# Four changes of order in a graph-network kernel: range reduction on TensorE, earlier transposes in strip 0, a later score transpose, and a copy ahead of a layer norm

## What was changed

Four edits. In phase 2, ACT copies the sums of strip s (`sums(s)`) before it makes the hidden activations of strip s-1 (`hidden(s - 1)`); formerly it was after. The transpose of the first scores F1 stands on PE at the start of strip 3 of phase x, formerly strip 2. The maximum over the partitions for the two scales is made by a PE transpose, a DVE maximum over one row, a PE product with a row of ones, and a DVE copy; formerly it was one instruction of POOL. In strip 0 the transposes of pairs 2 and 3 stand ahead of the first products, and so on by one step.

```diff
@@ -34,7 +34,7 @@
 LATE_PACE = [2, 2] + [1] * 12 + [0, 0]
 COMBINED = {2: (6,), 3: (7,), 4: (8,), 6: (9,), 7: (10,), 8: (11,), 10: (12,), 11: (13,)}
 EXPS_AT = (4, 4)
-F1_STRIP = 2
+F1_STRIP = 3
 HOOKS_B = (9, 11, 14)
 HOOKS_1 = (10, 14, 19)
 BANKS_A = ((2, 3), (4, 5))
@@ -88,7 +88,7 @@
 
 SEMAPHORES = """
...
-ranges_made ranges_all scales_made rx_high rxx_high rx_ready rxx_ready var_made rstd_made h_made f1_done f1_ps f1t_made scores_made
+ranges_made range_t ranges_top ranges_all scales_made rx_high rxx_high rx_ready rxx_ready var_made rstd_made h_made f1_done f1_ps f1t_made scores_made
...
@@ -224,6 +224,7 @@
         NETS = GH32[:, 2048:4096].rearrange("p (l n) -> p l n", n=512)
         ROWS = ST16[:].rearrange("p i c -> p (i c)").bitcast(F32).rearrange("p (k d) -> p k d", d=D)
         BG, BM, A1R, ONES = (ROWS[:, k, :] for k in range(4))
+        ROW1 = ST16[0:1, 1, :].bitcast(F32)[:, 0:D]
         FT = ST16[0:T].rearrange("p i c -> p (i c)").bitcast(F32)[:, 0:D]
         F1T = T4[:, 0, 0:T]
         EVx = EV[:, 0:1024].rearrange("p (b n) -> p b n", n=512)
@@ -494,6 +495,7 @@
                 for q in range(2):
                     g.did(pool.memset(CO[:, 3 * q + k:3 * q + k + 1], 1.0 / VS / LO ** k))
             g.did(pool.memset(COL[:, ONE:ONE + 1], 1.0))
+            g.did(pool.memset(ROW1, 1.0))
             g.did(pool.memset(COL[:, MH:MH + 1], -0.5))
             g.did(pool.memset(COL[:, TINY:TINY + 1], TH))
             for w in (0, RH):
@@ -501,11 +503,6 @@
                 g.did(pool.memset(PA[:, :, w + 263:w + 264], 0.0))
             g.sync()
             pool.nop().then_inc(sm("consts_made"), 1)
-
-            for k in range(2):
-                pool.wait_ge(sm("ranges_made"), k + 1)
-                pool.partition_all_reduce(COL[:, AMY + k:AMY + k + 1], SM[:, 3 + k:4 + k], 128, bass.bass_isa.ReduceOp.max)\
-                    .then_inc(sm("ranges_all"), 1)
 
             a0c = a0.rearrange("(k d) o -> k (d o)", k=2)
             for k, src in enumerate((a0c[0, :], a0c[1, :], a2.rearrange("d o -> (d o)"))):
@@ -602,7 +599,13 @@
                 dve.wait_ge(sm("rxx_high"), c + 1)
                 stt(RX[:, t, 384:512], PX2[:, t, :], col(SX), RX[:, t, 256:384], ALU.mult, ALU.subtract).then_inc(sm("rxx_ready"), 1)
 
-            dve.wait_ge(sm("ranges_all"), 1)
+            def range_all(k):
+                dve.wait_ge(sm("range_t"), k + 1)
+                red(SM[0:1, 6 + k:7 + k], ps[6][0:1, 0:D], AX.X, ALU.max).then_inc(sm("ranges_top"), 1)
+                dve.wait_ge(sm("ranges_all"), k + 1)
+                v.do(dve.tensor_copy(col(AMY + k), ps[7][:, 0:1]))
+
+            range_all(0)
             scales(AMY, SY).then_inc(sm("scales_made"), 1)
             dve.wait_ge(sm("scales_made"), 1)
             v.do(ts(SM[:, 16:17], col(SY), LO, None, ALU.mult))
@@ -614,7 +617,7 @@
             tt(SM[:, 4:5], SM[:, 4:5], SM[:, 5:6], ALU.max).then_inc(sm("ranges_made"), 1)
             dve.wait_ge(sm("rx_ready"), 1)
             split_y(2)
-            dve.wait_ge(sm("ranges_all"), 2)
+            range_all(1)
             scales(AMX, SX).then_inc(sm("scales_made"), 1)
             dve.wait_ge(sm("scales_made"), 2)
             dve.wait_ge(sm("rx_ready"), 2)
@@ -1501,10 +1504,11 @@
                 A(R2[:, pair(s), 0:D], T4[:, 2:4, :], ACT.Copy).then_inc(sm("hi_1"), 1)
 
 
-            def nets(s):
-
+            def sums(s):
                 act.wait_ge(sm("prod_2"), s + 1)
                 A(NETS[:, 0, 0:SW], ps[BANK_2[s % 2]][:, 0:SW], ACT.Copy).then_inc(sm("net_sb0"), 1)
+
+            def nets(s):
                 for l in range(3):
                     act.wait_ge(sm(f"net_ps{l + 1}"), s + 1)
                     for j in range(2):
@@ -1520,9 +1524,10 @@
                 ins.then_inc(sm("hb_2"), 1)
 
             for s in range(S):
+                sums(s)
+                if s > 0:
+                    hidden(s - 1)
                 nets(s)
-                if s < S - 1:
-                    hidden(s)
             evacuate("3", 0, 0, BANKS_3[0])
             hidden(S - 1)
             evacuate("3", 0, 1, BANKS_3[1])
@@ -1585,14 +1590,27 @@
                 kinds = range(3)
                 cross = [(k, c8) for c8 in range(8) for k in kinds]
                 line = [(k, c8) for k in kinds for c8 in range(8)]
+                def range_over(k):
+                    pe.wait_ge(sm("ranges_made"), k + 1)
+                    pe.transpose(ps[6][0:1, 0:D], SM[:, 3 + k:4 + k], IDF[:]).then_inc(sm("range_t"), 1)
+                    pe.wait_ge(sm("ranges_top"), k + 1)
+                    pe.matmul(ps[7][:, 0:1], ROW1[0:1, :], SM[0:1, 6 + k:7 + k], start=True, stop=True).then_inc(sm("ranges_all"), 1)
+
                 opened = [(k, c8) for c8 in range(8) for k in range(2)] + [(2, c8) for c8 in range(8)]
                 done = 0
                 for k, c8 in opened if s == 0 else cross if s == S - 1 else line:
                     if done == 0 and s == F1_STRIP:
                         f1_transposed()
                     if s == 0 and k == 0 and c8 % 2 == 0:
-                        transpose_pair(0, c8)
-                        transpose_pair(0, c8 + 1)
+                        if c8 == 0:
+                            transpose_pair(0, 0)
+                            transpose_pair(0, 1)
+                            range_over(0)
+                        if c8 < 6:
+                            transpose_pair(0, c8 + 2)
+                            transpose_pair(0, c8 + 3)
+                        if c8 == 4:
+                            range_over(1)
                     elif s == 0 and k == 2:
                         transpose_pair(1, c8)
                     elif 0 < s < S - 1 and done % 16 == 0:
```

## The computation

```python
h = relu(layernorm(x)); x = x + L0(h, h0, a, temp, adj)      # attention: softmax(leaky_relu(f1 + f2.T) masked by adj) @ h, twice
h = relu(layernorm(x)); x = x + L1(h, adj, adj, W_proj, ...) # tanh projection, then adj-weighted sum
h = relu(layernorm(x)); x = x + L2(h, x2, adj, adj, ...)     # below
h = relu(layernorm(x)); x = x + L3(h, y, adj, a1, a2)        # attention again, on y = input2
...
def conv(x, a, eps, W, b):          # L2 does it for h and for x2
    ax = a @ x
    h = ax + (1.0 + eps[0]) * ax
    for i in range(3):
        h = relu(h @ W[i].T + b[i])
    return h
merged = concatenate((conv(h, ...), conv(x2, ...)), axis=1)
return merged @ Wm.T + bm
```

## Baseline

| | |
|---|---|
| median of 3 runs | 1408.9 us (1405.25 to 1409.06) |
| the profiled execution | 1406.22 us, its span 1404.1 us |
| PE matmul busy | 1295.5 us (92%) |
| DVE busy | 912.9 us (65%) |
| ACT busy | 494.9 us (35%) |
| POOL busy | 80.5 us (6%) |
| mean granted PE clock | 0.983 |
| HBM read, written | 105.85 MB, 23.30 MB |

### Profiler output for the unedited kernel

The page is one execution under the profiler, slowest core; times in us unless marked ns, Lnnn a source line. Parts: engine busy times, 40 slices in busy tenths (PEclk is TensorE's granted clock), DMA queues, the critical chain, the costliest instruction groups (busy, mean ns, idle before and its releaser), DMA issues. The chain is left out here.

```text
span 1404.1 us, 28691 instructions
## 1 busy us (share of the span) xinstructions
PE 1295.5 (92%) x11753; PEld 1135.7 (81%) x11753; DVE 912.9 (65%) x2925; ACT 494.9 (35%) x845; POOL 80.5 (6%) x108
## 2 busy tenths in 40 slices
PE   2759899999999999999999999998788989999996
PEld 2649789999888888888888888886677778788885
DVE  4598998893666666444454435443876777978774
ACT  3525345553232323267767752112232231000000
POOL 1220001000000000010010001110000000000000
PEclk9979999999999999999999999999999999999998
DMA  7938889885111100211111131120011000211110
GB/s 247 301 120 262 267 299 331 272 256 179 31 43 35 39 16 24 86 46 31 31 46 31 31 111 42 39 102 25 24 34 35 26 25 16 61 31 46 32 42 18
DMA packets 85751, 131.06 MB, mean 93 GB/s; under 512 B 9344, under 2 KB 47392, under 8 KB 84592
## 3 DMA queue, kind: packets, MB, share of 16 engines
q1 hardware_dynamic: 83280, 120.24, 26.3%
q0 software_dynamic: 2336, 8.94, 2.2%
HBM read 105.85 MB, written 23.30 MB: 92 GB/s over the span
## 5 line engine op out<-in xcount | busy, mean ns | idle before, releaser
L1636 PE MATMUL ps<-RR,GH 128*128 128x264 f16 (+1 forms) x3072 | 688.8, 275 | 5.5 <-DVE GH L1043 3.3
L1636 PE MATMUL ps<-RR,AT 128*128 128x264 f16 (+1 forms) x3072 | 688.7, 275 | 0.0
L1636 PEld LDWEIGHTS ps<-RR,GH 128*128 128x128 fp8e4 x3072 | 300.9, 98 | 49.4 <-issue 4.7
L1636 PEld LDWEIGHTS ps<-RR,AT 128*128 128x128 fp8e4 x3072 | 300.9, 98 | 43.9
L1355 ACT ACTIVATE AT<-ps 128x1024 uint8<-128x1024 bf16 x128 | 130.6, 1024 | 177.9 <-PE ps L1573 177.9
L689 DVE TENSOR_SCALAR STG<-F1R,F2N 128x256 uint8<-128x256 f32 x640 | 174.8, 347 | 0.0
L1430 ACT ACTIVATE EV<-ps 128x264 f32<-128x264 f32 x128 | 42.6, 384 | 281.5 <-PE ps L1636 249.1
L1612 PE MATMUL ps<-RR,AT 128*128 128x256 f16 x1024 | 127.7, 278 | 15.1 <-DVE RR L597 9.4
L1465 ACT ACTIVATE AT<-AT,COL 128x2048 fp8e4<-128x2048 uint8 x64 | 126.0, 1993 | 13.3 <-PE ps L1636 13.3
L1791 PE MATMUL ps<-AT,RR 128*128 128x256 fp8e4 x1024 | 126.6, 276 | 0.1
L1617 PE MATMUL ps<-AT,RR 128*128 128x256 fp8e4 x1024 | 124.9, 274 | 0.0
(11 more groups left out here) (226 smaller groups left out, 1192.7 us busy)
## 6 DMA issues: line engine op xcount, KB each, us to landing
STG<-in_adj_dram SPq DMA_DIRECT2D x128, 256.0 KB, 4.4
BUF<-in_adj_dram SPq DMA_DIRECT2D x128, 256.0 KB, 3.9
r_s<-AT POOLq DMA_DIRECT2D x8, 528.0 KB, 5.2
RR<-r_s SPq DMA_DIRECT2D x2, 2112.0 KB, 7.8
ax_s<-EV SPq DMA_DIRECT2D x16, 256.0 KB, 3.9
BUF<-in_x_dram SPq DMA_DIRECT2D x32, 128.0 KB, 2.3
ra_s<-AT POOLq DMA_DIRECT2D x1, 2112.0 KB, 10.2
RR<-ra_s SPq DMA_DIRECT2D x2, 1056.0 KB, 5.3
```

The costliest lines, as they stand in the source:

```text
L1636: ins = pe.matmul(ps[banks[it][g]][:, 0:width], left(s, jb, it) if g else GHf[:, s % 2, o:o + D], right[jb // 16][:, jb % 16, g * width:(g ...
```

## Timing with the edit

The edit saved 0.51% of the run time.

| | before | after |
|---|---|---|
| median of 5 runs each | 1408.9 us (1405.25 to 1412.33) | 1401.13 us (1399.26 to 1402.9) |
| the profiled execution, its span | 1406.22 us, 1404.1 us | 1402.9 us, 1399.6 us |
| PE matmul busy | 1295.5 us (92%) | 1304.0 us (93%) |
| DVE busy | 912.9 us (65%) | 913.7 us (65%) |
| mean granted PE clock | 0.983 | 0.976 |

The ratio of after to before is 0.9949, its 95% interval 0.9927 to 0.9971: 7.8 us faster by the medians. PE is busy for longer although the span is shorter, since more of its work runs at the lower clock.

A forecast was written before the change was run, and what follows sets the result against it. PE, busy for 92% of the span, was taken as the bound, so waits count only on PE or what feeds it. 18 plus 4.5 less 11 gave 11.5 us off 1408.9: 1397.4 us, range 1389 to 1406.

The forecast's parts named there:

- the early copy in phase 2: Phase 2: PE's 25.4 us of waits in 15 strips for the copy L1507 mostly go, minus 18 us.
- 4.5 us off at the start: Start: x, for which DVE waits 15.98 us, and F1 with it come some 4.5 us earlier.
- the later transpose of F1: Phase x: little freed at strip 2, DVE's chain slips 10 us, PE loses 10 us plus clock: plus 11 us.
- 1.5 us in twelve of the 15 strips: Phase 2: gain kept per strip by the early copy, since DVE's row copy already holds two strips; minus 18 us.
- small term for the clock: Phase x, later transpose of F1: about 1 us of lower PE clock, within the plus 11 us.
- Earlier transposes bring this forward by some 4.5 us: Start: x's load is issued behind strips that the transposes release, so earlier transposes bring x some 4.5 us forward.

## Review

### Why the prediction was right, and where it was off

The forecast was 1397.4 us within 1389 to 1406, faster with a chance of 0.8; measured were 1401.1 us, 7.8 us less than before where 11.5 were forecast. It was a sum of three terms: 18 us off by the early copy in phase 2, 4.5 us off at the start, and 11 us on by the later transpose of F1. The first and the third had the right cause and nearly the right size; the second counted the transposes ahead in strip 0 as a gain, and they cost time.

The main cause of the outcome is the copy of the sums ahead of the hidden activation, reduced by the later transpose of F1. On the kernel before, the copy alone took 17.5 us off (1390.76 against 1408.28 us), the later transpose alone added 10.3 us (1418.59 us), and the two edits of the start together took 2.2 us off (1406.09 us, not clear of noise). Taking the later transpose back in the full change gave 1389.15 us, 12.0 us less than the full change.

*The copy, forecast at 18 us.* ACT ran a hidden activation, which waits for a layer norm of DVE and POOL, ahead of a copy that needs only PE's sums. With the order turned, the first net layer starts without a wait. By the medians 17.5 us came back, but phase 2 itself shrank by only 15.3 us in the traces, both in the full change and with the copy alone. So the 18 us were somewhat too many for this phase, and that they lie so close to 17.5 is in part luck. The waits of PE tell why not all of the 25.4 us for the copy came back: 5.4 us went to DVE's row copy in two early strips, where DVE makes four groups of mask codes each (4.8 to 10.2 us), 3.3 us to the activation that still stands behind the hidden one, and the rest, 1.4 us, is of the size of the lower clock behind those longer waits (the net outputs behind the two long ones took 2.04 and 2.05 us instead of 1.13). The forecast had counted 1.5 us in twelve of the 15 strips and held out these two, for the right reason. In the later strips, net outputs are 11.42 us apart after (1061.15 and 1072.57) and were 12.83 us apart before (1069.31 and 1082.14): 1.41 us a strip. Ten such distances give 14 us, and all that comes earlier in the phase gives only 1.3 us. The timeline of phase 2 after shows the new order and how little slack is left:

```profile
1063.55 0.38 ACT L1509 ACTIVATE GH<-ps 128x256 f32<-128x256 f32 x1 [3.11 <-PE ps L1809]
...
1064.22 0.60 PE L1768 MATMUL ps<-GH,STG 128*128 128x256 f32 x2
...
1064.76 0.88 ACT L1523 ACTIVATE BUF<-BUF,MV 128x128 f32<-128x128 f32 x2 [0.83 <-DVE MV L929]
...
1066.60 0.73 PEld L1768 LDWEIGHTS ps<-GH,STG 128*128 128x128 f32 x4 [0.32 <-ACT GH L1515]
...
1068.98 0.30 PEld L1788 LDWEIGHTS ps<-BUF,ST 128*128 128x128 f32 x2 [0.22 <-DVE BUF L1081]
...
1073.76 0.42 DVE L1071 TENSOR_TENSOR BUF<-BUF,ps 128x256 f32<-128x256 f32 x1 [1.21 <-PE ps L1779]
```

The copy (L1509) now runs at 1063.55, ahead of the hidden activation (L1523) at 1064.76. Weight loads wait 0.32 and 0.22 us behind ACT and DVE, and DVE itself is idle only 1.21 us before the output: there PE's work sets the pace, closely followed by the others.

*The later transpose of F1, forecast at plus 11 us.* The mechanism held; its small term for the clock was too small. Little is freed at strip 2, since its products need a combine that DVE makes behind F1: PE's wait there stays, 13.84 us where it was 15.50. DVE waits 10.16 us for the transpose, and then 6.85 us instead of 5.23 for the scores to come back from memory. Its next combine comes at 137.09 (forecast 138), which is 81.56 us behind the start of the layer norm and was 70.04 us behind it before: DVE's chain slipped by 11.5 us where 10 were forecast. Strips 4 and 5 wait 7.92 and 4.64 us, where strip 5 had waited 2.83 us before: 9.7 us more, 10 forecast. Alone the edit cost 10.3 us, in the full change 12.0 us. With the transpose a quarter into strip 2, where PE's order ahead of the strip is that of the changed kernel but DVE is served in time, the kernel took 1390.89 us, so it is DVE's wait that costs and not PE's order.

*The start, forecast at minus 4.5 us.* This is the step that failed: "Earlier transposes bring this forward by some 4.5 us", where "this" is the arrival of x, for which DVE's layer norm waits. Both edits of the start together moved the layer norm from 57.91 to 55.53 us and, alone on the kernel before, gave 2.2 us with an interval that holds no effect; on top of the early copy they gave 1.6 us (1389.15 against 1390.76 us). The maximum on TensorE alone, with the transposes in their old places, gave 5.1 us (1402.94 against 1408.03 us, ratio 0.9967, 0.9956 to 0.9978). What the step missed is that a transpose waits on PE in front of all that stands behind it in the program. With the transposes ahead, pairs 2 and 3 stand in front of strip 0's first products and wait for loads up to 23.12 us, while the operands of those products were ready near 20 us: without them ahead the products started at 19.99 us. The second maximum shows the same. DVE had its input ready at 26.43 us, had done its other work by 28.36 us and then sat idle for 3.08 us, until 31.44 us, for a transpose that PE reached only behind two more pairs; without the transposes ahead that idle time was 0.22 us. So the transposes ahead did not bring x forward, they held it back by some 2 to 3 us: its load was issued at 41.34 us without them and between 43.21 and 44.60 us in the four kernels with them, and the layer norm began at 52.94 us without them and between 54.58 and 56.09 us with them.

*The clock.* The forecast allowed 1 us for it in the later transpose of F1. Behind the waits of 7.92 and 4.64 us the granted clock is 0.51 and 0.53, the 1.2 GHz level, and the first 16 products take 3.59 and 3.54 us, where 16 such products took 1.92 us at a granted clock of 1.00 (the 2.4 GHz level, 111.80 us). That is 3.3 us for the two strips, an estimate from these rows. One by one, the products of 256 columns start 0.212 us apart at the lower level (137.43 to 140.82, where the next transposes start) and 0.109 us apart at the upper (111.80 to 113.55). The Trainium skill, in "TensorE: Matmul & The Clock Gate", section "Wait — 56ns, not 53.3ns?", has matmuls start columns / 1.2 GHz apart when cold, and columns / 2.4 GHz plus 2.5 ns when warm. For 256 columns that gives an estimate of 213 and 109 ns, and this trace agrees.

A further 1.7 us lies in phase 1, which took 117.8 us in the changed kernel's trace and 116.1 us in that of before. In its first 30 us the granted clock was 0.94 against 1.00 before, behind the same wait of 2.2 us; in the changed kernel it was 0.50 from 838 to 840 us. This is no effect of the change. The six other kernels, each with some of the four edits, have 117.8 us and a granted clock of 0.94 in this stretch as well, whichever edits they have, so it is the one trace of before that differs there. Why it kept the clock stays open.

### What to carry to other kernels

When an operation is moved later on the busiest engine, look first at who reads its result: here the transpose of F1, 0.27 us long and moved by one strip, cost 10 to 12 us, because DVE needed it 10 us sooner and handed its delay to PE one and two strips later. On an engine whose instructions wait for each other in program order, put what is ready ahead of what waits, as the copy ahead of the hidden activation did; and putting a transpose ahead of products is worth it only if its load has landed. Measure edits that come in one change one by one: of four, two gave 17.5 and 5.1 us (the early copy and the maximum on TensorE) and two took back 10 to 12 and about 3 us (the later transpose of F1 and the transposes ahead in strip 0). The last figure is the difference of two kernels, 1406.09 and 1402.94 us.

### What the runs showed of the hardware

For the maximum over 128 partitions by POOL, 7.8 us passed the first time from DVE's input to DVE's use of it (13.55 to 21.39), of which 7.4 us passed before the instruction began and 0.38 us were the instruction. The second time 1.85 us passed (31.33 to 33.18), and DVE had other work all the while; no wait stands in front of its use:

```profile
31.44 0.77 POOL L507 PARTITION_ALL_REDUCE COL<-SM  x1 [10.08 <-DVE SM L614]
...
33.18 0.15 DVE L586 TENSOR_SCALAR SM<-COL 128x1 f32<-128x1 f32 x1
```

By a transpose, a reduction over one row, a product with ones and a copy it took 2.9 us the first time (13.56 to 16.45, two pairs of transposes partly in front). The second time, without the transposes ahead, it took 1.2 us from the transpose on (28.66 to 29.87), in which DVE waited 0.22 and 0.47 us. So the gain lies at the first use, where POOL began 7.4 us late; what held it there the profile does not show. The Trainium skill, in "GPSIMD Engine Reference", section "Engine selection", names GPSIMD as the engine to reduce along the partitions. Here, for a single column, the way over TensorE and VectorE made the kernel 5.1 us faster (1402.94 against 1408.03 us), with strip 0's first product at 19.99 us where it had been at 24.84, and the measurement decides.

The arrival of x scatters by itself: with the same start the layer norm began at 57.91, 57.66 and 60.56 us in three kernels, and with both edits of the start at 55.53, 54.58, 56.09 and 55.24 us. An effect of 2 us there is not read from one trace. The issue of its load moves less: 45.77, 46.20 and 47.23 us in the three, and 43.81, 43.21, 44.60 and 44.24 us in the four.
